# A two-layer graph attention kernel: late projections, late norm, and heads divided two at a time

**Profiler page.** One profiled execution on the slowest core, in us unless ns is written; L12 is line 12 of the kernel. 1 busy time (PEld: TensorE's weight loads), 2 busy tenths in 40 slices (PEclk: granted clock), 3 DMA queues, 4 the chain that ended last, 5 costly groups with the idle time before them and its releaser, 6 DMA issues.

```text
span 490.4 us, 20233 instructions; the slowest of 8 cores (482.2 to 490.4 us)
## 1 busy us (share of the span) xinstructions
PE 441.1 (90%) x8956; PEld 409.1 (83%) x8956; DVE 399.1 (81%) x829; ACT 372.0 (76%) x500; POOL 176.7 (36%) x285
## 2 busy tenths in 40 slices
PE   5999979999989987899989999999989999887760
PEld 5777869998979987799978999999988999886760
DVE  0448948866997998687997998787997997989994
ACT  2426986696758997899966988999849969999413
POOL 0006330332045345434422525554324425564213
PEclk9989889999998999899999999999999999989795
DMA  7955994322037221110004111110012212220004
GB/s 204 309 186 121 332 295 164 107 71 85 5 94 216 48 45 45 45 45 3 3 8 131 46 45 45 46 47 3 3 47 101 80 41 94 89 89 4 1 3 172
DMA packets 16599, 43.14 MB, mean 88 GB/s; under 512 B 1920, under 2 KB 4608, under 8 KB 16384
## 3 DMA queue, kind: packets, MB, share of 16 engines
q1 hardware_dynamic: 16224, 41.82, 27.3%
q10 hardware_dynamic: 288, 0.04, 0.0%
HBM read 37.39 MB, written 4.46 MB: 85 GB/s over the span
## 4 chain that ended last, share of the span: by engine, by line
PE 48%; DVE 24%; ACT 10%; issue 9%; DMA 5%; POOL 2%; SPq 0%; ACTq 0%; DVEq 0%; POOLq 0%
PE acc L1136 23%; PE wide L1175 10%; ACT neg L561 5%; PE wide L1161 4%; PE misc L1161 4%; DVE neg L888 3%; DVE xs L975 3%; DMA rows<-s_home 2%; DVE total L922 2%; DVE far L913 2%; PE acc L1175 2%; PE acc L1161 2%; ACT adj_rows L561 1%; PE wide L1233 1%; DMA neg<-in_W0T 1%
## 5 line engine op out<-in xcount | busy, mean ns | idle before, releaser
L561 ACT ACTIVATE neg<-rows,sd 128x1024 fp8e4<-128x1024 f32 x168 | 182.4, 1141 | 14.2 <-DMA rows<-s_home 14.2
L1136 PE MATMUL acc<-y_parts,pos 128*128 128x65 f16 x2816 | 123.6, 196 | 9.9 <-DVE pos L895 6.0
L1136 PE MATMUL acc<-y_parts,neg 128*128 128x65 f16 x2816 | 122.1, 196 | 3.0 <-DVE y_parts L901 3.0
L1136 PEld LDWEIGHTS acc<-y_parts,pos 128*128 128x128 fp8e4 x2816 | 108.9, 100 | 16.4 <-DVE pos L895 6.8
L490 POOL TENSOR_TENSOR y<-h_ones,pvq 128x260 f32<-128x260 f32 x128 | 92.1, 744 | 73.6 <-DVE y_parts L901 58.0
L1136 PEld LDWEIGHTS acc<-y_parts,neg 128*128 128x128 fp8e4 x2816 | 104.9, 99 | 3.6 <-DVE y_parts L901 3.6
L498 POOL TENSOR_TENSOR y_parts<-y,y_parts 128x260 f16<-128x260 f32 x64 | 47.1, 756 | 132.9 <-ACT y_parts L569 132.8
L1136 PEld LDWEIGHTS acc<-y_parts,adj_rows 128*128 128x128 fp8e4 x1792 | 60.6, 98 | 3.2 <-DVE y_parts L901 0.9
L1136 PE MATMUL acc<-y_parts,adj_rows 128*128 128x65 f16 x1792 | 61.8, 194 | 1.2 <-DVE y_parts L901 0.7
L561 ACT ACTIVATE adj_rows<-rows,sd 128x1024 fp8e4<-128x1024 f32 x56 | 61.0, 1142 | 0.0
L1175 PE MATMUL wide<-weight,xT 128*128 128x272 f32 x160 | 45.1, 429 | 4.2 <-issue 3.0
(11 more groups left out here) (140 smaller groups left out, 647.8 us busy)
## 6 DMA issues: line engine op xcount, KB each, us to landing
rows<-s_home SPq DMA_DIRECT2D x31, 512.0 KB, 5.3
adj_rows<-in_adjT SPq DMA_DIRECT2D x12, 512.0 KB, 12.6
xs<-in_x SPq DMA_DIRECT2D x8, 512.0 KB, 8.3
out_x<-xs SPq DMA_DIRECT2D x8, 512.0 KB, 2.8
weight<-in_W SPq DMA_DIRECT2D x4, 512.0 KB, 15.9
xs<-in_adjT SPq DMA_DIRECT2D x4, 512.0 KB, 14.9
xs<-in_xT SPq DMA_DIRECT2D x4, 512.0 KB, 11.3
xT<-in_xT SPq DMA_DIRECT2D x3, 512.0 KB, 9.6
```

The lines of the kernel that those rows point to most:

```text
L561: nc.scalar.activation(edge_bufs(G)[0][:, t, :], s_ps[:, :] if G == 0 else rows[G % ROW_BUFS][:, :], ACT.Sign, bias=sd[graph(u)][:, t, H + ...
L1136: last = nc.tensor.matmul(acc[bank % ACCS][:, at:at + KD], edge[:, t, cols], y_parts[G % 2][:, k, t, part], start=(t == 0 and part == 0), ...
```

**Starting point.**

| | before |
|---|---|
| time, median of 3 runs | 492.31 us (491.89 to 492.45) |
| profiled execution | 492.19 us |
| its span on the slowest core (core 1) | 490.4 us |
| spans of the 8 cores | 482.2 to 490.4 us |
| TensorE matmul busy | 441.1 us (90%) |
| VectorE busy | 399.1 us (81%) |
| ScalarE busy | 372.0 us (76%) |
| GpSimd busy | 176.7 us (36%) |
| chain that ended last, by engine | PE 48%, DVE 24%, ACT 10%, issue 9%, DMA 5%, POOL 2% |

**Reference program.**

```python
h = x @ W                                   # per head: 1024 x 64
e = leaky_relu(s_src[:, None] + s_dst[None, :] (+ b), 0.2)
att = softmax(where(adj > 0, e, -inf))      # per head: 1024 x 1024
out = (relu)(att @ h)
x = layernorm(x + out)                      # over the 512 features
```

**Change tried.** Four things. (1) The upper projections of unit 3 go from slots 47, 51, 55, 58, 61 of unit 2 and 1, 5, 9 of unit 3 to slots 55, 59, 62 of unit 2 and 1, 5, 9, 13, 17 of unit 3. (2) `total`, `den`, `inv` and `o` hold two heads: `weights`, `combine` and the residual run once for two heads, after every second one. The last two heads stay apart. (3) In unit 3 the norm of unit 2 is applied at slots 46, 48, 50, 52 and not at 11, 15, 22, 30; `out` of graph 0 is stored by the queue after all row loads. (4) From unit 1 on the load of a unit's second row waits until its first row has landed.

```diff
-                   *([SLOTS * k + s for s in (47, 51, 55, 58, 61, SLOTS + 1, SLOTS + 5, SLOTS + 9)] for k in (1, 2))]
+                   [SLOTS + s for s in (47, 51, 55, 58, 61, SLOTS + 1, SLOTS + 5, SLOTS + 9)],
+                   [2 * SLOTS + s for s in (55, 59, 62, SLOTS + 1, SLOTS + 5, SLOTS + 9, SLOTS + 13, SLOTS + 17)]]
...
+        LAST_APPLY = [46, 48, 50, 52]
...
+            def row_loads(G):
+
+                return (G - 1) // ROW_BUFS + 1 if G % ROW_BUFS else G // ROW_BUFS
...
-                    if u - 1 >= B and h >= H - PAIRS // 2:
-                        store_out(u - 1, PAIR * (h - H + PAIRS // 2))
-                        store_out(u - 1, PAIR * (h - H + PAIRS // 2) + 1)
+                    if h == 1:
+                        sp.wait_ge(rows_in[H * u % ROW_BUFS], 16 * row_loads(H * u))
                     load_row(H * u + h)
+            for k in range(PAIRS):
+                store_out(UNITS - B, k)
...
-                        if ends and job(APPLY, s) is not None:
-                            for t in range(PAIR * job(APPLY, s), PAIR * (job(APPLY, s) + 1)):
+                        k = job(APPLY if prep else LAST_APPLY, s) if ends else None
+                        if k is not None:
+                            for t in range(PAIR * k, PAIR * (k + 1)):
                                 apply_tile(u - 1, t)
...
-                nc.vector.tensor_scalar(den[:, tiles, :], total[G % 2][:, tiles, K:KD], inv_bound[q][:, 0:1], TINY,
+                nc.vector.tensor_scalar(den[:, heads, tiles], pair[:, heads, tiles, K], inv_bound[q][:, 0:1], TINY,
                                         ALU.mult, ALU.max).then_inc(dens, 1)
                 dve.wait_ge(dens, step + 1)
-                nc.vector.reciprocal(inv[:, tiles, :], den[:, tiles, :]).then_inc(dens, 1)
+                nc.vector.reciprocal(inv[:, heads, tiles], den[:, heads, tiles]).then_inc(dens, 1)
...
+                sums = total[G // TWO % 2][:, heads, tiles, 0:K]
...
-                    nc.vector.tensor_tensor(o[:, tiles, :], total[G % 2][:, tiles, 0:K], weight_of, ALU.mult)\
-                      .then_inc(combined, 1)
...
+                    nc.vector.tensor_tensor(o[:, heads, tiles, :], sums, weight_of, ALU.mult).then_inc(combined, 1)
+
+            def residual_of(G, heads, tiles):
+
+                n = heads.stop - heads.start
+                h = G % H
+                x_h = xs[graph(G // H)][:, tiles, h * K:(h + n) * K].rearrange("p t (h c) -> p h t c", h=n)
+                nc.vector.tensor_tensor(x_h, o[:, heads, tiles, :], x_h, ALU.add).then_inc(residual, 1)
...
-                        if G > 0 and it == 0:
-                            weights(G - 1, slice(0, T), 2 * (G - 1))
+                        if it == 0 and G > 0 and G % TWO == 0:
+                            weights(G - TWO, BOTH, slice(0, T), G - TWO)
+                        if it == 0 and last:
+                            weights(G - 1, FIRST, slice(0, T), G - 1)
...
-                        if G > 0 and it == (LAST_RESIDUAL_AT if last else RESIDUAL_AT):
-                            combine(G - 1, slice(0, T), 2 * (G - 1))
-                            add_residual(G - 1)
+                        if G > 0 and G % TWO == 0 and it == RESIDUAL_AT:
+                            combine(G - TWO, BOTH, slice(0, T), G - TWO)
+                            add_residual(G - TWO, BOTH, G // TWO - 1)
```

More of the change, by code:

```diff
@@ L54 @@
 CHUNK = 2
+TWO = 2
 NCHUNK = T // CHUNK
@@ L138, in gat_two_layers @@
         far = [sb(f"far{k}", [P, BANK_TILES, KD], fp32) for k in range(2)]
[L139 to L142, removed]
+        total = [sb(f"total{k}", [P, TWO, T, KD], fp32) for k in range(2)]
+        den = sb("den", [P, TWO, T], fp32)
+        inv = sb("inv", [P, TWO, T], fp32)
+        o = sb("o", [P, TWO, T, K], fp32)
         stats = sb("stats", [P, T, 6], fp32)
@@ L504, in rstd_pair @@
                 tiles = slice(k * PAIR, (k + 1) * PAIR)
+                wait(pool, applied, T * u)
                 pool.wait_ge(normed, 2 * PAIR * (n + 1))
@@ L921, in read_near, with weights @@
                 parts = acc[n % ACCS][:, 0:(b - a) * W2].rearrange("p (t k c) -> p t k c", k=2, c=KD)
-                nc.vector.tensor_tensor(total[G % 2][:, a:b, :], parts[:, :, 0, :], far[n % 2][:, 0:b - a, :], ALU.add)\
+                nc.vector.tensor_tensor(total[G // TWO % 2][:, G % TWO, a:b, :], parts[:, :, 0, :], far[n % 2][:, 0:b - a, :], ALU.add)\
                   .then_inc(acc_read, 1)
-            def weights(G, tiles, step):
+            def weights(G, heads, tiles, step):
                 u, h = divmod(G, H)
-                q = graph(u)
-                dve.wait_ge(acc_read, acc_group(G, tiles.stop - 1)[0] + 1)
+                q, pair = graph(u), total[G // TWO % 2]
+                dve.wait_ge(acc_read, acc_group(G + heads.stop - 1 - heads.start, tiles.stop - 1)[0] + 1)
@@ L935, in weights, with combine @@
                 if h == 0:
[L937 to L942, removed]
+                    nc.vector.tensor_scalar(empty[q][:, :, 0], den[:, 0, :], TINY, None, ALU.is_equal).then_inc(empties, 1)
+            def combine(G, heads, tiles, step):
+                ch, ct = heads.stop - heads.start, tiles.stop - tiles.start
+                weight_of = inv[:, heads, tiles].rearrange("p h (t a) -> p h t a", a=1).to_broadcast([P, ch, ct, K])
+                sums = total[G // TWO % 2][:, heads, tiles, 0:K]
@@ L943, in combine @@
                 dve.wait_ge(dens, step + 2)
                 if layer(G // H) == 0:
-                    nc.vector.scalar_tensor_tensor(o[:, tiles, :], total[G % 2][:, tiles, 0:K], 0.0, weight_of,
+                    nc.vector.scalar_tensor_tensor(o[:, heads, tiles, :], sums, 0.0, weight_of,
                                                    ALU.max, ALU.mult).then_inc(combined, 1)
                 else:
-                    nc.vector.tensor_tensor(o[:, tiles, :], total[G % 2][:, tiles, 0:K], weight_of, ALU.mult)\
-                      .then_inc(combined, 1)
@@ L951, in add_residual @@
-            def add_residual(G):
+                    nc.vector.tensor_tensor(o[:, heads, tiles, :], sums, weight_of, ALU.mult).then_inc(combined, 1)
[4 more added lines that the diff above has]
+                nc.vector.tensor_tensor(x_h, o[:, heads, tiles, :], x_h, ALU.add).then_inc(residual, 1)
+            def add_residual(G, heads, step):
@@ L952, in add_residual @@
                 u, h = divmod(G, H)
-                x_h, o_h = xs[graph(u)][:, :, h * K:(h + 1) * K], o[:, :, :]
-                dve.wait_ge(combined, G + 1)
-                wait(dve, filled, fills_before(G))
+                dve.wait_ge(combined, step + 1)
+                wait(dve, filled, fills_before(G + heads.stop - 1 - heads.start))
                 if h == 0 and layer(u) == 0:
                     dve.wait_ge(x_in[u], 16 * PAIRS)
-                nc.vector.tensor_tensor(x_h, o_h, x_h, ALU.add).then_inc(residual, 1)
+                residual_of(G, heads, slice(0, T))
@@ L960, in _ @@
+            BOTH, FIRST, SECOND = slice(0, TWO), slice(0, 1), slice(1, 2)
+            DONE_LAST = HEADS // TWO
             RESIDUAL_AT, LAST_RESIDUAL_AT = 6, 3
@@ L972, in fill_tile @@
                     dve.wait_ge(empties, u + 1)
-                wait(dve, residual, heads)
+                wait(dve, residual, heads // TWO)
                 x_t = xs[q][:, t, :]
@@ L979, in norm_stats @@
                 if t == 0:
-                    dve.wait_ge(residual, H * (u + 1))
+                    dve.wait_ge(residual, H // TWO * (u + 1))
                     dve.wait_ge(filled, T * (u + 1))
@@ L991, in finish_pair @@
                 tiles = slice(k * PAIR, (k + 1) * PAIR)
[L992 to L995, removed]
+                weights(G, SECOND, tiles, step)
+                combine(G, SECOND, tiles, step)
+                dve.wait_ge(combined, DONE_LAST + k + 1)
                 if k == 0:
-                    dve.wait_ge(residual, G)
+                    dve.wait_ge(residual, DONE_LAST)
                     dve.wait_ge(filled, T * UNITS)
-                nc.vector.tensor_tensor(x_h, o[:, tiles, :], x_h, ALU.add).then_inc(residual, 1)
-                dve.wait_ge(residual, G + k + 1)
+                residual_of(G, SECOND, tiles)
+                dve.wait_ge(residual, DONE_LAST + k + 1)
                 for t in range(tiles.start, tiles.stop):
@@ L1073, in _ @@
                         read_near(G, it)
-                        if G > 0 and it == (LAST_RESIDUAL_AT if last else RESIDUAL_AT):
-                            combine(G - 1, slice(0, T), 2 * (G - 1))
-                            add_residual(G - 1)
+                        if G > 0 and G % TWO == 0 and it == RESIDUAL_AT:
+                            combine(G - TWO, BOTH, slice(0, T), G - TWO)
+                            add_residual(G - TWO, BOTH, G // TWO - 1)
+                        if last and it == LAST_RESIDUAL_AT:
```

(4 more changed lines are left out.)

**Forecast.** TensorE was taken as the limit until unit 3 begins, near 370 us, and no longer in unit 3, where VectorE limits. Terms 4 + 2 + 1 = 7 us gave 485.3 us, range 481.0 to 489.5.

**After the run.** The kernel now needs 0.53% less time.

The changed kernel takes 489.08 us (median of 7 runs, 488.25 to 489.56); the kernel before, timed again beside it, 491.89 us (7 runs, 489.89 to 493.35). The ratio is 0.9947, 95% interval 0.9928 to 0.9967: faster beyond its interval, by 2.6 us by the ratio and 2.8 by the medians, where 7 had been forecast. The profiled execution took 488.25 us, with a span of 486.3 us on the slowest core (core 1, as before).

What follows compares the result with a forecast made beforehand.

Steps and rivals of the forecast that it cites:

- the late norm: Unit 2's norm applied late in unit 3: VectorE then runs nearly without gaps, 4 us gained.
- two heads at once: Fixed part of four VectorE operations saved, 0.5 us a pair; 2 us counted, from the end of unit 2 on.
- the first row: ScalarE's wait for unit 3's first row, 7.0 us: loaded alone and score store freed earlier, 1 us gained.
- the moved projections: Two tiles more in unit 3's first slots, two fewer before: no work removed, 0, within 1 us.
- way to the other side: Projections pile 4 us onto TensorE's full first 18 slots of unit 3, doubled division delays edges: 494 us; slower 0.06.

**Why the prediction was right in its direction and wrong in its size.**

The forecast was 7 us faster, 485.3 us, as a sum of 4 us for the late norm, 2 us for two heads at once, 1 us for the first row and nothing for the moved projections. Measured: 489.08 us against 491.89, ratio 0.9947 (0.9928 to 0.9967), and in a repeat on another chip 495.21 against 499.31, ratio 0.9924 (0.9899 to 0.9950). The time lay inside the range of 481.0 to 489.5, near its upper end; the gain was 2.8 and 4.1 us. Two terms of the sum were wrong, the zero for the moved projections, which cost 1.5 us, and the row's 1 us, which brought nothing that shows. The other two held, and 7 less these 2.5 leaves 4.5 us, near the repeat's 4.1.

**The main cause of the gain is the late norm,** and the main cause that it stayed short of 7 us is the moved projections: of the 2.9 us missing in the repeat they account for 1.5, as shown below. With the norm of unit 2 applied early again and everything else of the change kept, the kernel took 499.47 us, beside 500.31 for the kernel before and 495.41 for the change without its rows in turn: 4.1 us, with the forecast at 4. The mechanism was as forecast. In the kernel before, ScalarE applied eight tiles of 0.8 us between unit 3's signs and waited 3.7 us for GpSimd in front of them; VectorE is busy 39.6 of 40 us from 420 to 460 us, where it had 38.0. From 380 to 430 us VectorE waits 2.3 us for signs in the changed kernel and 5.6 us with only the norm early again, on each of the 8 cores.

**Two heads at once were sized right.** With the heads divided one by one and the rest of the change kept, the kernel took 497.95 us, 2.5 us more than 495.41 us; 2 were forecast. Heads 16 to 31 show 1.8 to 2.2 us of it. VectorE's busy time fell by 8.5 us in all, 0.57 us a pair where 0.5 had been estimated, and most of it didn't shorten the kernel; that it fell where TensorE was the limit, as the prediction said, is argued from the busy shares. The Trainium skill ("VectorE: DVE Perf Modes", section on the TRN2 errata) states that an operation of VectorE on SBUF pays a fixed extra time per instruction, which a single large tile pays once, and gives an fp32 `tensor_tensor` add as (N+151)/0.96 ns, 1,224, 691 and 291 ns for 1,024, 512 and 128 elements. The trace agrees to 1 ns in the residual adds' medians and minima (ns min/median/max; the changed kernel, then the one before):

```profile
L966 DVE TENSOR_TENSOR xs<-o,xs x20: 291/1224/1570, 100.6 to 478.1; 128x1024 f32<-128x1024 f32 x15, 128x128 f32<-128x128 f32 x4, 128x512 f32<-128x512 f32 x1
```

```profile
L958 DVE TENSOR_TENSOR xs<-o,xs x31: 691/692/1032, 81.4 to 472.0; 128x512 f32<-128x512 f32 x31
```

The mean of 1,309 ns mixes eleven adds of 1,224 to 1,226 ns with four of 1,529 to 1,570 ns. In the trace GpSimd is at work beside all or part of each of the four, and beside none of the eleven.

**The step that failed is the projections' zero.** The prediction said that moving unit 3's upper projections to later slots removes no work and counted 0, within 1 us, since two tiles fewer before balance two more behind. They don't balance. Moved alone in the kernel before, they made it 1.5 us slower (500.78 against 499.31, ratio 1.0034, 1.0017 to 1.0052). Put back, they made heads 16 to 31 of the changed kernel 1.4 to 1.8 us shorter, 192.3 us against 193.7 to 194.1. The two tiles taken from the end of unit 2 gave nothing: heads 16 to 24 took 105.0 us with the tiles there and 104.9 without them. VectorE is the fuller engine there, 18.5 of 20 us in the kernel before and 19.5 in the changed one, while TensorE has gaps:

```profile
350.00:370.00 20.00, 18.39 (x406) 17.15 (x403) 18.54 (x39) 10.89 (x15) 5.55 (x11) 1.00 0.20 76
```

```profile
350.00:370.00 20.00, 17.92 (x432) 17.32 (x429) 19.48 (x41) 13.43 (x18) 6.36 (x12) 0.91 0.22 69
```

In unit 3's first 18 slots TensorE had no idle time left, and a tile of 1.8 us at slot 13 made head 25 last 13.8 us and not 12.1. The delay reached VectorE by way of ScalarE, which copies a projection before the next signs: it waited 4.2 us for projections from 380 to 430 us with the move and 2.0 without it, and VectorE 2.3 us for signs with it and none without. The prediction had this as its way to the other side and read the full TensorE in the same row (9.4 of 10 us), but gave it no price in the sum.

**The move ate what the late norm brought to unit 3's heads 25 and 26.** Together these two took 26.4 us in the kernel before and 26.4 in the changed one (medians of the cores). With the projections put back they took 24.7, with the norm early again 28.4: the move cost 1.7 us there and the late norm gave 2.0. TensorE stays in the chain of the changed kernel to slot 21, at 418.6 us, where it had left it behind the projection of slot 9, at 395.1 us; within unit 3 the gain shows only from head 27 on, 1.5 us in heads 27 and 28 and 1.4 to 1.9 in 29 and 30. Taken out one at a time, the late norm is worth 4.1 us, the pairs 2.5 and the move minus 1.1 to minus 1.8, about 5 us together; the whole showed 4.1 in its repeat, with 2.5 to 5.0 inside its interval, so that the parts may well add up. Everything but the move made heads 16 to the end 5.6 us shorter than before, 192.3 against 197.9, near the 6 us forecast for norm and pairs.

**The row's microsecond was wrong.** The prediction counted 1 us for a shorter wait for unit 3's first row of scores, mainly because that row would be loaded alone. The change without the wait for the first row took 495.41 us at a ratio of 0.9912 (0.9893 to 0.9931), inside the interval of the whole change's repeat (0.9899 to 0.9950), and heads 16 to the end took 193.9 us in it against 193.7 and 194.1. ScalarE waited 4.8 us for unit 3's first row without that wait and 4.9 us with it on the slowest cores, 4.9 against 4.8 and 5.3 as medians of the cores. The fall of ScalarE's wait, from 6.2 us by the median of the cores, comes from elsewhere. With the heads divided one by one it is 5.8 us, so that part of it seems to go with the pairs, by which, as the prediction said too, VectorE frees the store of the scores sooner; that the kernel gains by it isn't shown.

**What stays open** is the 1.3 us between the first comparison (2.8 us) and the repeat (4.1 us). Their intervals overlap, so that it may be scatter. In the first pair of profiles the median core's span fell by 6.4 us, from 486.8 to 480.4, and the slowest one's by 4.1, from 490.4 to 486.3; over its seven runs the changed kernel's median core took 482.4 us, so that the profile flatters it by 2. The slowest core, core 1, was 3.5 us later than before at the end of head 1 (87.7 against 84.2 us), in a stretch where its clock fell to half and where the change has done little yet:

```profile
60.00:75.00 15.00, 10.25 (x182) 9.35 (x179) 7.76 (x17) 10.42 (x12) 4.09 (x6) 0.73 0.92 308
```

In the kernel before the same 15 us of core 1 had TensorE busy for 11.9 us at a mean clock of 0.84:

```profile
60.00:75.00 15.00, 11.91 (x228) 10.78 (x225) 7.41 (x18) 12.63 (x16) 4.09 (x6) 0.84 0.93 304
```

In the repeat the slowest core gained as much as the median one (4.3 and 4.6 us), so that this looks like scatter in which core is late early on, and no cost of the change that shows in every run.

**What to carry to other kernels.**

Work that only moves costs and gives by the limit of the two stretches: ask of both what ends last there, and give the side where the moved engine has no idle time a price up to its full length, the other one near zero. Here 3.6 us of TensorE went from a stretch where VectorE was the fuller engine to one that TensorE filled, and cost 1.5 us; by the traces the same kernel without the move is the better one, by 1.4 to 1.8 us. An operation that an in-order engine does for a far deadline, and before which it waits for another, belongs behind that engine's last urgent work: eight tiles of 0.8 us moved so gave 4 us.

**What the runs showed of the hardware.**

The chips of the experiments granted less clock than that of the first pair. From 75 to 150 us, the changed kernel in the first trace and in the repeat (core 1, core 4):

```profile
75.00:150.00 75.00, 71.71 (x1318) 65.36 (x1316) 57.47 (x109) 50.63 (x72) 18.95 (x26) 1.00 0.24 72
```

```profile
75.00:150.00 75.00, 74.42 (x1202) 66.26 (x1201) 51.38 (x95) 48.41 (x68) 18.52 (x24) 0.81 0.17 56
```

The kernel before took 500.31 and 499.31 us on these two chips and 491.89 us on the first, and most of the difference arises in the stretch at 0.81: in the two traces of the changed kernel head 7 ends at 170.4 and at 179.3 us (medians of the cores), and heads 16 to the end differ by 0.4 us. In the run with the early norm the clock was 1.00 again from 210 to 360 us, with TensorE busy 148.0 of 150 us:

```profile
210.00:360.00 150.00, 148.03 (x3175) 138.58 (x3172) 130.76 (x249) 134.38 (x187) 67.48 (x100) 1.00 0.12 38
```

The Trainium skill ("TensorE: Matmul & The Clock Gate", Part 1, on the peak-current limiter) states that 13/16 of the clock, 0.81, is granted once three cores of a die run dense matmuls, and held while the load lasts. The 0.81 agrees. That it is held while the load lasts doesn't: the load had not ended at 210 us, where the clock was full again.

The clock also fell after idle time of TensorE near the end. In the changed kernel TensorE was busy 7.4 of 10 us up to 450 us, then had half the clock:

```profile
440.00:450.00 10.00, 7.39 (x219) 7.02 (x215) 9.89 (x16) 10.00 (x12) 4.87 (x5) 1.00 0.11 38
450.00:457.00 7.00, 4.53 (x80) 4.37 (x81) 6.93 (x17) 7.00 (x10) 2.50 (x4) 0.51 0.27 100
457.00:470.00 13.00, 13.00 (x408) 13.00 (x406) 12.31 (x28) 1.61 (x3) 0.00 (x0) 1.00 0.24 85
```

The 7 us at half the clock are of the 1.2 GHz level, the rest of the 2.4 GHz one, and TensorE then works 13 us without a gap to catch up. No run here kept it busy through this stretch, so what that drop costs wasn't tried.

The moved projections brought such a fall to the end of unit 2. The changed kernel's mean clock from 350 to 370 us was 0.91, with TensorE busy 17.9 of 20 us; in the kernel before it was 1.00, with 18.4 us busy. Half the clock, the 1.2 GHz level, was granted for a short stretch between 350 and 371 us on 7 of the 8 cores, in the repeat on 5, and with the move alone on 7; in the kernel before and in the changed one with the projections put back it was so on none of the 16 cores. What it costs isn't shown: in the repeat heads 16 to 24 took 104.5 to 105.5 us on the cores with the fall and 104.4 to 104.5 on those without, but with the move alone the one core without it took longest, 107.0 us.
